# Squared channels: a sum over three chunks moved from TensorE to GpSimd

## The chip, the core and the metric

One NeuronCore of a Trainium2 chip runs the whole program. The time is device time in microseconds of one execution; a run's time is compared with that of other runs as a median. TensorE (PE) does matrix multiplications, VectorE (DVE), ScalarE (ACT) and GpSimd (POOL) work element by element, and SyncE (SP) issues most DMAs. Each engine works through its own instructions in program order, and semaphores tie the engines together.

## The reference, cut to what matters

An audio tower of one layer: patches are embedded, a Mamba-2 block with its residual follows, and then a mixture of three experts of which one is taken per sequence. The change lies in the gated norm at the end of the Mamba-2 block:

```python
y = ys.transpose(1, 0, 2, 3) + D[None, None, :, None] * xh
y = y.reshape(b, l, D_INNER)                                   # D_INNER = 384
g = y * jax.nn.silu(z)
g = g * jax.lax.rsqrt(jnp.mean(g * g, -1, keepdims=True) + EPS) * rms_w
return g @ W_out + x
```

The input is 64 sequences of 256 samples with 128 features. A sequence gives 31 patches; all values are float32.

## The kernel before

Stage one embeds and runs the Mamba-2 block. It takes 8 groups of 8 sequences; a group is two tiles (`j` = 0, 1) of 4 sequences, which is T = 124 tokens each, so 248 tokens (`T2`). The 384 inner channels lie on the partitions in NC = 3 chunks of 128, tokens along the free dimension. Stage two sorts the sequences by expert, gathers their rows by GpSimd's indirect DMAs, and runs the two layers of the chosen expert in 18 tiles.

Stage one is a software pipeline, its order written out by hand in one `body(g)` for each engine. Body `g` of every engine holds the embedding of group `g`, the projection, convolution and step sizes of group `g - 1`, the scan, gating and output projection of group `g - 2`, and the store of the rows of group `g - 3`. Bodies 0 to 9 are run. An engine stands at any wait until its semaphore has come, with all that follows it in its program queued behind.

What the change and the steps of the prediction touch:

- VectorE's `gating_y` and `gating_z` (L1171, L1180) make `gated` [128, 3, 248]. ScalarE squares it into `gsq` of the same shape (L1008, semaphore `a_sq`).
- TensorE's `emit(u)` first multiplies `gated` by `W_out` (L1515) and then, after `a_sq`, sums `gsq` over the channels with `gsq` as the stationary operand and a column of ones as the moving one (L1520): two tiles by three chunks, each float32 matmul showing as two records with a weight load each. The sum goes to two columns of the bank of the projection, VectorE makes `msq` of them (L1251), and GpSimd the reciprocal root `rrms` (L861), which scales the rows `hrow` (L1262).
- After `emit`, TensorE transposes the next input (L1381) and starts the next body with `prepare`: products of `CT` and `BC` (L1460), then the decays `deceye` against `same` (L1467), then transposes (L1474).
- GpSimd makes `dteye` (L897) and `deceye` (L905) of group `g - 1` at the end of its body. `dteye` waits for the step sizes `dt`, which VectorE computes in small steps between the steps of the convolution (L1241: three for each of four chunks, `acc` and `taps` both in SBUF). `deceye` waits for the decay `dec`, which ScalarE takes from `dtA` (VectorE, L1226, L1229).
- Ahead of `dteye` in GpSimd's body stand `root_b` and `skip_factors` of group `g`; `scale` (L815, L816) multiplies and adds tiles of 192 columns; L849 and L852 split the experts' weights.

The lines of GpSimd's body next to the place of the edit:

```python
                if live(g - 1):
                    q = g - 1
                    st = Steps(pool, p_dt, 2, q)
                    pool.wait_ge(v_sp, SP * q + SP_DT)
```

Of the kernel before, what the change touches and what calls it, by code (L numbers as in the profile page):

```python
# [27 lines left out]
ALU = mybir.AluOpType  # L28
# [11 lines left out]
def need(eng, s, n):  # L40

    if isinstance(n, int) and n <= 0:
        return
    eng.wait_ge(s, n)
# [23 lines left out]
def audio_tower(nc, x, tok_W, tok_b, tok_gamma, tok_beta, ln_w, ln_b, W_in, conv_w, conv_b, dt_bias,  # L68
                A_log, D, rms_w, W_out, Wg, W1, b1, W2, b2, out):
    NSEQ, S, F = x.shape  # L70
    DM, KP = tok_W.shape
# [5 lines left out]
    T = SB * NP  # L77
# [4 lines left out]
    NC = DI // 128  # L82
# [22 lines left out]
    with ctx:  # L105
        def sb(name, shape, dt=F32, stack=ctx):
            return stack.enter_context(nc.sbuf_tensor(name, shape, dt))

        def sem(name):
            return ctx.enter_context(nc.semaphore(name))  # L110
# [10 lines left out]
        ones = sb("ones", [128, 128])  # L121
# [116 lines left out]
        gsq = sb("gsq", [128, NC, T2], stack=one)  # L238
# [27 lines left out]
        bP = (bank[4], bank[5])  # L266
# [50 lines left out]
        t_y = sem("t_y")  # L317
        v_gate = sem("v_gate")
        a_sq = sem("a_sq")
        t_out = sem("t_out")  # L320
        v_o = sem("v_o")
        p_o = sem("p_o")
# [366 lines left out]
        def live(g):  # L689

            return not isinstance(g, int) or 0 <= g < NG
# [83 lines left out]
        def _(pool):  # L775
            gp = nc.gpsimd
# [25 lines left out]
            def root_a(q, j):  # L802

                st = Steps(pool, p_ln[j], LNP, q)
                pool.wait_ge(v_emb, EMB * (2 * q + j) + EMB_STAT)
                st.then(gp.tensor_tensor(rs0[:, j, 0:1], mv0[:, j, 1:2], eps[0:T, 0:1], ALU.add))
                st.did(gp.tensor_tensor(rs0[:, j, 1:2], rs0[:, j, 0:1], neg_half[0:T, 0:1], ALU.pow))
                assert st.n == LNP_RS0

            def scale(q, j):  # L810

                st = Steps(pool, p_ln[j], LNP, q)
                st.n = LNP_RS0
                pool.wait_ge(v_ln[j], VLN * q + VLN_H0)
                st.then(gp.tensor_tensor(h0[:, j, :], h0[:, j, :], gamma[:, :], ALU.mult))  # L815
                st.did(gp.tensor_tensor(h0[:, j, :], h0[:, j, :], beta[:, :], ALU.add))  # L816
                assert st.n == LNP_H0

            def root_b(q, j):

                st = Steps(pool, p_ln[j], LNP, q)
                st.n = LNP_H0
                pool.wait_ge(v_ln[j], VLN * q + VLN_STAT)
                need(pool, a_skip, 2 * (q - 1) + j + 1)
                st.then(gp.tensor_tensor(rs1[:, j, 0:2], mv1[:, j, 1:2].broadcast_to((T, 2)), var_k[0:T, :],
                                         ALU.mult))
                st.then(gp.tensor_tensor(rs1[:, j, 0:2], rs1[:, j, 0:2], var_c[0:T, :], ALU.add))  # L830
                st.did(gp.tensor_tensor(rs1[:, j, 2:4], rs1[:, j, 0:2], neg_half[0:T, :], ALU.pow))
                assert st.n == LNP_RS1

            def skip_factors(q, j):

                st = Steps(pool, p_ln[j], LNP, q)
                st.n = LNP_RS1
                st.settle()  # L840
                st.did(gp.tensor_tensor(rs1[:, j, 4:5], rs1[:, j, 2:3], ones[0:T, 0:1], ALU.add))
                st.then(gp.tensor_tensor(rs1[:, j, 5:6], rs1[:, j, 2:3], mv1[:, j, 0:1], ALU.mult))
                st.did(gp.tensor_tensor(rs1[:, j, 5:6], rs1[:, j, 5:6], minus_one[0:T, :], ALU.mult))
                assert st.n == LNP_SKIP

            def split_experts(i):

                pool.wait_ge(a_w1, 2 * i + 2)
                gp.tensor_tensor(W1l[:, ds(i * FF, FF)], w1raw[:, :],  # L849
                                 W1h[:, ds(i * FF, FF)].bitcast(F32), ALU.subtract).then_inc(p_w1, 1)  # L850
                chunks = ds(i * (FC // 2), FC // 2)
                gp.tensor_tensor(W2s[:, chunks, DM:2 * DM], w2raw[:, :, :],  # L852
                                 W2s[:, chunks, 0:DM].bitcast(F32), ALU.subtract).then_inc(p_w1, 1)

            def body(g):
                if live(g - 1):
                    scale(g - 1, 1)
                    root_b(g - 1, 1)
                if live(g - 3):
                    pool.wait_ge(v_o, OV * (g - 3) + OV_MS)  # L860
                    gp.tensor_tensor(rrms[:, :], msq[:, :], neg_half[0:T, :], ALU.pow).then_inc(p_o, 1)  # L861
                if live(g - 2):

                    u = g - 2
                    pool.wait_ge(v_mix, 4 * u + 3)
                    need(pool, t_y, 2 * u)
                    gp.tensor_tensor(
                        mix[:, 1, :, :].rearrange("p h (n q) -> p h n q", q=SB),
                        score[:, 1, :].rearrange("p (n q) -> p n q", q=SB).unsqueeze(1)
                        .broadcast_to((T, H, NP, SB)),  # L870
                        prod[:, H:2 * H, :].unsqueeze(3).broadcast_to((T, H, NP, SB)),
                        ALU.mult).then_inc(p_mix, 1)
                if live(g - 1):
                    skip_factors(g - 1, 1)
                if not isinstance(g, int) or 2 <= g < NG - 1:
                    split_experts(g - 2)
                elif g == NG - 1:
                    split_experts(PIECES - 1)
                if live(g - 3):
                    u = g - 3  # L880
                    st = Steps(pool, p_o, PO, u)
                    st.n = PO_RR
                    pool.wait_ge(v_o, OV * u + OV_STAT)
                    st.then(gp.tensor_tensor(var2[:, :], mv2[:, :, 1], eps[0:T, :], ALU.add))
                    st.did(gp.tensor_tensor(hrow[:, :, DM + 1], var2[:, :], neg_half[0:T, :], ALU.pow))
                if live(g):
                    root_a(g, 0)
                    scale(g, 0)
                    root_b(g, 0)
                    skip_factors(g, 0)  # L890

                if live(g - 1):
                    q = g - 1
                    st = Steps(pool, p_dt, 2, q)
                    pool.wait_ge(v_sp, SP * q + SP_DT)
                    need(pool, v_mix, 4 * (q - 1) + 3)
                    st.did(gp.tensor_tensor(dteye[:, :, :],  # L897
                                            eye[:, :].unsqueeze(1).broadcast_to((T, 2 * H, NP)),
                                            dt[:, :].unsqueeze(2).broadcast_to((T, 2 * H, NP)), ALU.mult))
                if live(g):  # L900
                    root_a(g, 1)
                if live(g - 1):
                    pool.wait_ge(a_dt, 3 * q + 3)
                    need(pool, t_sd, 4 * (q - 1) + 2)
                    st.did(gp.tensor_tensor(deceye[:, :, :],  # L905
                                            eye[:, :].unsqueeze(1).broadcast_to((T, 2 * H, NP)),
                                            dec[:, :].unsqueeze(2).broadcast_to((T, 2 * H, NP)), ALU.mult))
            bodies(pool, body, 3, NG - 1, NG + 2)
            stage_two_pool(pool)

# [450 lines left out]
        def _(pe):  # L1361
            te = nc.tensor

            pe.wait_ge(p_ident, 2)
            for c in range(2):
                pe.wait_ge(c_wt[c], 16)
                for r in range(PL // 2):
                    for t in range(2):
                        by_tap = wtraw[:, c, :].rearrange("p (f t) -> p t f", t=PL)
                        last = te.transpose(bank[r][:, (2 * t + c) * DH:(2 * t + c + 1) * DH],  # L1370
                                            by_tap[:, 2 * r + t, :], ident[0:DH, 0:DH])
# [136 lines left out]
            def emit(u):  # L1508

                if isinstance(u, int) and u == 0:  # L1510
                    pe.wait_ge(v_wo, NC + 1)
                pe.wait_ge(v_gate, 4 * u + 4)
                for j in range(2):
                    for c in range(NC):
                        te.matmul(bP[0][0:T, j * DM:(j + 1) * DM], gated[:, c, j * T:(j + 1) * T],  # L1515
                                  WO[:, c, :], start=(c == 0), stop=(c == NC - 1))
                pe.wait_ge(a_sq, u + 1)
                for j in range(2):
                    for c in range(NC):
                        last = te.matmul(bP[0][0:T, 2 * DM + j:2 * DM + j + 1],  # L1520
                                         gsq[:, c, j * T:(j + 1) * T], ones[:, 0:1],
                                         start=(c == 0), stop=(c == NC - 1))
                last.then_inc(t_out, 1)

            def body(g):
# [69 lines left out]
```

## Time and profile before

| | us |
|---|---|
| median of 3 runs | 392.44 |
| lowest and highest of them | 391.38, 394.78 |
| the profiled execution, own time | 390.18 |
| its span in the trace | 388.0 |
| busy: PE, DVE, ACT, POOL | 329.8, 242.0, 173.3, 197.1 |

The span runs from the first to the last recorded instruction; 2.2 us of the execution lie around it. Stage one ends at about 268 us of the span with the last averages, and stage two starts its first gather at about 280 us. The profiled execution was 2.3 us faster than the median.

### The profile page before, as it was taken

The page shows a single profiled execution, that of the slowest core. Times are in us where ns is not written, and L with a number is a line of the kernel's source. Part 1 is how long each engine was busy: PE and PEld are TensorE (multiplying, and loading weights), DVE is VectorE, ACT ScalarE, POOL GpSimd, SP SyncE. Part 2 cuts the span into 40 slices and gives each one's busy share as a digit, 9 for nine tenths or more (in the row PEclk, how much of TensorE's full clock was granted, in tenths as well). Part 3 has the DMA queues.
Part 4 walks back from the last instruction along what each step waited for, and adds up shares of the span by engine and source line. Part 5 has one row for each costly group of instructions (what it writes and reads, how often), then busy time and mean ns, then how long its engine had stood idle before and what let it go on. Part 6 is the DMA issues. An engine that isn't in the chain of part 4 may idle for free.

```text
span 388.0 us, 8936 instructions
## 1 busy us (share of the span) xinstructions
PE 329.8 (85%) x2600; PEld 314.9 (81%) x2601; DVE 242.0 (62%) x724; ACT 173.3 (45%) x373; POOL 197.1 (51%) x353
## 2 busy tenths in 40 slices
PE   2849997999999999999999699572149999999992
PEld 2849897999999989999999599472039999999992
DVE  1705587979979977879799765615225544554531
ACT  1702465675764755847637446000024443344430
POOL 2003537558558476486594711300354676767533
PEclk9987999999999989999999755765559999999998
DMA  7731114041050320410200000000111111111000
GB/s 206 197 108 57 57 35 144 2 122 57 23 175 3 96 101 5 128 63 10 77 3 26 4 13 16 2 18 10 39 32 32 34 40 40 32 28 35 20 19 21
DMA packets 16618, 20.64 MB, mean 53 GB/s; under 512 B 7047, under 2 KB 12821, under 8 KB 16397
## 3 DMA queue, kind: packets, MB, share of 16 engines
q1 hardware_dynamic: 12556, 17.15, 14.8%
q0 software_dynamic: 4032, 3.12, 3.3%
q8 instruction: 16, 0.26, 0.3%
q14 instruction: 14, 0.11, 0.1%
HBM read 16.83 MB, written 3.25 MB: 52 GB/s over the span
## 4 chain that ended last, share of the span: by engine, by line
PE 51%; DVE 15%; POOL 9%; DMA 9%; issue 8%; SPq 5%; ACT 1%; POOLq 1%; DVEq 0%
PE bank L614 10%; DMA hid<-hrow 6%; PE bank L1449 5%; PE bank L1396 4%; PE bank L1400 3%; PE bank L1398 3%; DVE acc L1241 3%; PE bank L640 3%; PE bank L642 3%; PE bank L644 3%; PE bank L654 3%; SPq L714 3%; PE bank L1515 2%; PE bank L1488 2%; PE bank L1381 2%
## 5 line engine op out<-in xcount | busy, mean ns | idle before, releaser
L1396 PE MATMUL bank<-WT,xTh 128*124 128x192 f32 x256 | 71.7, 280 | 0.0
L1398 PE MATMUL bank<-WT,xTh 128*124 128x192 f32 x256 | 70.4, 275 | 0.0
L1400 PE MATMUL bank<-WT,xTl 128*124 128x192 f32 x256 | 70.4, 275 | 0.0
L1396 PEld LDWEIGHTS bank<-WT,xTh 128*124 128x124 f32 x256 | 49.4, 193 | 0.0
L1398 PEld LDWEIGHTS bank<-WT,xTh 128*124 128x124 f32 x256 | 49.3, 193 | 0.0
L1400 PEld LDWEIGHTS bank<-WT,xTl 128*124 128x124 f32 x256 | 49.1, 192 | 0.0
L1241 DVE SCALAR_TENSOR_TENSOR acc<-taps,cw,acc 128x240 f32<-128x240 f32 (+2 forms) x96 | 44.5, 464 | 3.9 <-ACT acc L978 3.9
L1449 PE MATMUL bank<-xnh,WIh 96*128 96x248 f32 x112 | 33.7, 301 | 0.0
L1449 PE MATMUL bank<-xnl,WIh 96*128 96x248 f32 x112 | 33.0, 295 | 0.0
L1449 PE MATMUL bank<-xnh,WIl 96*128 96x248 f32 x112 | 32.9, 294 | 0.0
L426 POOL DMA_INDIRECT rows<-hid,idg x18 | 26.2, 1456 | 11.9 <-issue 11.9
L640 PE MATMUL bank<-W2s,hTh 128*124 x108 | 29.6, 274 | 2.4 <-DVE hTl L578 1.7
L437 POOL DMA_INDIRECT out<-res,ids x18 | 24.6, 1367 | 13.4 <-issue 13.4
L472 ACT ACTIVATE hTh<-bank 128x372 fp32r<-128x372 f32 x36 | 15.3, 478 | 32.4 <-PE bank L654 32.4
L642 PE MATMUL bank<-W2s,hTh 128*124 x108 | 29.4, 272 | 0.0
L644 PE MATMUL bank<-W2s,hTl 128*124 x108 | 29.2, 270 | 0.0
L614 PE MATMUL bank<-W1h,bTh 96*124 x72 | 28.1, 390 | 0.5 <-issue 0.5
L457 ACT ACTIVATE hg<-bank 124x384 f32<-124x384 f32 x36 | 17.7, 492 | 20.3 <-PE bank L614 20.3
L1381 PE MATMUL bank<-ident,xraw 128*128 128x128 f32 x128 | 19.8, 305 | 7.5 <-DVE xTl L1063 7.5
L614 PE MATMUL bank<-W1h,bTl 96*124 x72 | 25.0, 347 | 0.0
L614 PE MATMUL bank<-W1l,bTh 96*124 x72 | 24.9, 346 | 0.0
L1381 PEld LDWEIGHTS bank<-ident,xraw 128*128 128x128 f32 x128 | 16.4, 160 | 9.2 <-DMA xraw<-in_x 6.4
(193 smaller groups left out, 922.7 us busy)
## 6 DMA issues: line engine op xcount, KB each, us to landing
xraw<-in_x SPq DMA_DIRECT2D x16, 512.0 KB, 4.8
w1raw<-in_L_ffn_W SPq DMA_DIRECT2D x6, 288.0 KB
w2raw<-in_L_ffn_W SPq DMA_DIRECT2D x6, 288.0 KB, 4.7
wtraw<-in_L_tok_W SPq DMA_DIRECT2D x2, 768.0 KB, 7.1
hid<-hrow SPq DMA_DIRECT2D x16, 94.0 KB
wiraw<-in_L_attn_W_in SPq DMA_DIRECT2D x1, 676.5 KB, 11.8
CT<-BC SPq DMA_DIRECT2D x8, 62.0 KB, 4.9
woraw<-in_L_attn_W_out SPq DMA_DIRECT2D x1, 288.0 KB
```

Source lines behind the costliest of these rows:

```text
L426: gp.indirect_dma_start(out=rows[:, p, :], out_offset=None, in_=hid, in_offset=bass.IndirectOffsetOnAxis(ap=idg[:, p:p + 1], axis=0), boun ...
L437: gp.indirect_dma_start(out=out_rows, out_offset=bass.IndirectOffsetOnAxis(ap=ids[:, p:p + 1], axis=0), in_=res[:, p, :], in_offset=None, ...
L614: last = te.matmul(eU[f][0:T, 0:FH], a[0:k, par, c * T:(c + 1) * T], b[0:k, w], start=(n == 0), stop=(n == 5))
L640: te.matmul(eD[p][0:T, 0:DM], hTh[:, p, c * T:(c + 1) * T], high, start=(c == 0), stop=False)
L642: te.matmul(eD[p][0:T, 0:DM], hTh[:, p, c * T:(c + 1) * T], rest, start=False, stop=False)
L644: last = te.matmul(eD[p][0:T, 0:DM], hTl[:, p, c * T:(c + 1) * T], high, start=False, stop=(c == FC - 1))
L1241: st.did(ve.scalar_tensor_tensor(a[:, :, back * SB:T], p[:, :, 0:T - back * SB], cw[:, i, TAPS - 1 - back:TAPS - back], a[:, :, back * SB: ...
L1381: last = te.transpose(bT[h][:, r * 128:(r + 1) * 128], xraw[:, j, (4 * h + r) * F:(4 * h + r + 1) * F], ident[:, :])
L1396: te.matmul(bE[0:T, 0:DM], hi[:, t % ST, w], WT[:, t, 0:DM], start=(t == 0), stop=False)
L1398: te.matmul(bE[0:T, 0:DM], hi[:, t % ST, w], WT[:, t, DM:2 * DM], start=False, stop=False)
L1400: last = te.matmul(bE[0:T, 0:DM], lo[:, t % ST, w], WT[:, t, 0:DM], start=False, stop=(t == PL - 1))
L1449: last = te.matmul(bIn[i][:, 0:T2], w[:, c, col:col + 128], a[:, c, :], start=(n == 0), stop=(n == 5))
```

## The change

GpSimd gets a new step in its body, ahead of `dteye`: it waits for the squares of group `g - 2` and adds chunks 1 and 2 onto chunk 0 of `gsq`, 248 columns of 128 partitions each, with a wait on its own semaphore `p_sq` after each addition. TensorE waits for the second addition in place of the squares, and sums chunk 0 alone over the partitions: one matmul a tile and not three.

```diff
+        p_sq = sem("p_sq")
...
+                if live(g - 2):
+                    u = g - 2
+                    sq = Steps(pool, p_sq, NC - 1, u)
+                    pool.wait_ge(a_sq, u + 1)
+                    for c in range(1, NC):
+                        sq.then(gp.tensor_tensor(gsq[:, 0, :], gsq[:, 0, :], gsq[:, c, :], ALU.add))
                 if live(g - 1):
                     q = g - 1
                     st = Steps(pool, p_dt, 2, q)
...
-                pe.wait_ge(a_sq, u + 1)
+                pe.wait_ge(p_sq, (NC - 1) * (u + 1))
                 for j in range(2):
-                    for c in range(NC):
-                        last = te.matmul(bP[0][0:T, 2 * DM + j:2 * DM + j + 1],
-                                         gsq[:, c, j * T:(j + 1) * T], ones[:, 0:1],
-                                         start=(c == 0), stop=(c == NC - 1))
+                    last = te.matmul(bP[0][0:T, 2 * DM + j:2 * DM + j + 1], gsq[:, 0, j * T:(j + 1) * T],
+                                     ones[:, 0:1], start=True, stop=True)
                 last.then_inc(t_out, 1)
```

## Rows read from the trace of the kernel before

**Rows 1.** The page's busy time of each engine: us, share, instructions.

```profile
PE 329.8 (85%) x2600; PEld 314.9 (81%) x2601; DVE 242.0 (62%) x724; ACT 173.3 (45%) x373; POOL 197.1 (51%) x353
```

**Rows 2.** Tile gsq, TensorE: min/median/max ns, first and last start.

```profile
L1520 PE MATMUL bank<-ones,gsq x96: 167/247/346, 83.6 to 259.2; 128*124 128x1 f32 x96
```

**Rows 3.** Chain of work that ended last, bodies 4 and 5: start us, us, what.

```profile
137.74 0.81 POOL deceye L905
...
163.47 1.20 PE bank L1520 x12
```

**Rows 4.** Timeline of body 5, ScalarE, GpSimd and VectorE: start us, us, engine, line.

```profile
158.97 0.81 ACT L1008 ACTIVATE gsq<-gated 128x744 f32<-128x744 f32 x1
...
162.46 0.81 POOL L897 TENSOR_TENSOR dteye<-eye,dt 124x372 f32<-124x372 f32 x1 [2.75 <-DVE dt L1222]
...
161.64 0.45 DVE L1241 SCALAR_TENSOR_TENSOR acc<-taps,cw,acc 128x224 f32<-128x224 f32 x1
...
162.56 0.73 DVE L1226 TENSOR_TENSOR dtA<-dt,rate 124x12 f32<-124x12 f32 x1
```

**Rows 5.** Groups by line, GpSimd: busy us, mean ns, idle before.

```profile
L852 POOL TENSOR_TENSOR W2s<-w2raw,W2s 128x576 f32 (+1 forms) x6 | 8.5, 1412 | 0.0
```

**Rows 6.** Timeline, VectorE and GpSimd, same instructions beside each other and apart.

```profile
65.18 2.26 DVE L1144 TENSOR_TENSOR mix<-score,prod 124x744 f32<-124x744 f32 x1
...
90.47 0.93 DVE L1144 TENSOR_TENSOR mix<-score,prod 124x744 f32<-124x744 f32 x1
...
181.02 0.21 DVE L1206 RECIPROCAL dtw<-dtw 124x12 f32<-124x12 f32 x1
...
181.15 0.64 DVE L1241 SCALAR_TENSOR_TENSOR acc<-taps,cw,acc 128x224 f32<-128x224 f32 x1
...
65.07 1.57 POOL L867 TENSOR_TENSOR mix<-score,prod 124x744 f32<-124x744 f32 x1 [0.46 <-DVE prod L1133]
...
166.38 0.59 POOL L816 TENSOR_TENSOR h<-h,beta 124x192 f32<-124x192 f32 x1
...
180.78 0.77 POOL L816 TENSOR_TENSOR h<-h,beta 124x192 f32<-124x192 f32 x1
```

**Rows 7.** Timeline, GpSimd's deceye of bodies 5 and 6.

```profile
164.71 0.81 POOL L905 TENSOR_TENSOR deceye<-eye,dec 124x372 f32<-124x372 f32 x1
...
190.88 0.80 POOL L905 TENSOR_TENSOR deceye<-eye,dec 124x372 f32<-124x372 f32 x1
```

**Rows 8.** Timeline, TensorE's deceye product that follows emit of bodies 2 to 7.

```profile
86.49 0.89 PE L1467 MATMUL bank<-deceye,same 124*124 124x372 f32 x2
...
112.49 0.89 PE L1467 MATMUL bank<-deceye,same 124*124 124x372 f32 x2
...
138.68 1.31 PE L1467 MATMUL bank<-deceye,same 124*124 124x372 f32 x2 [0.28 <-POOL deceye L905]
...
166.15 0.89 PE L1467 MATMUL bank<-deceye,same 124*124 124x372 f32 x2
...
191.97 0.89 PE L1467 MATMUL bank<-deceye,same 124*124 124x372 f32 x2
...
216.94 1.08 PE L1467 MATMUL bank<-deceye,same 124*124 124x372 f32 x2 [0.45 <-POOL deceye L905]
```

**Rows 9.** Windows of 2 us: PE, PEld, DVE, ACT, POOL busy, granted clock, DMA, GB/s.

```profile
60.00:62.00 2.00, 0.71 (x3) 0.44 (x4) 0.85 (x1) 1.10 (x3) 1.74 (x3) 1.00 0.94 307
...
138.00:140.00 2.00, 1.72 (x8) 0.94 (x7) 0.66 (x1) 0.49 (x2) 1.72 (x3) 0.75 0.33 109
140.00:142.00 2.00, 2.00 (x11) 2.00 (x11) 1.74 (x7) 1.19 (x3) 0.90 (x3) 0.50 0.42 168
```

**Rows 10.** Chain of work that ended last, bodies 8 and 9.

```profile
241.87 1.20 PE bank L1520 x12
...
250.66 11.30 DMA hid<-hrow
```

**Rows 11.** Timeline of body 9, VectorE.

```profile
262.08 0.74 DVE L1262 SCALAR_TENSOR_TENSOR hrow<-bank,rrms,skip 124x192 f32<-124x192 f32 x2 [2.46 <-DMA hid<-hrow]
```

## The prediction

> **What bounds the kernel now.** I read the page's busy times first: TensorE has work on it for 85% of the span, GpSimd for 51% [rows 1]. That is an average over two stages, and the change lies in stage one alone, so the next view is the chain of work that ended last, bodies 2 to 9. It changes its engine: in body 4 it runs through GpSimd and VectorE (`deceye` is one of its pieces), in body 5 through TensorE, the sums of squares among it [rows 3]. So neither engine bounds stage one; two loops of nearly the same length do. One is TensorE's own work. The other runs over VectorE and GpSimd, through the convolution, `dt`, `dteye`, `dec` and `deceye`, back to TensorE.
>
> They meet at TensorE's product with `deceye`. Where TensorE stands waiting there, the product starts 0.14 us after `deceye` ends (137.74 + 0.80 = 138.54, start at 138.68) [rows 3, 8]. In bodies 5 and 6 `deceye` plus 0.14 would be 165.66 and 191.82, and the product starts at 166.15 and 191.97 [rows 7, 8]: TensorE is the later one by 0.49 and 0.15 us. Of the other four products shown, two have a wait for `deceye` written on them, and by the timeline the remaining two also start within 0.13 us of its end. What TensorE saves ahead of this point is worth 0.49 and 0.15 us in two bodies, and nothing in the other four.
>
> **What is removed.** L1520 has 96 records for 8 groups, 12 for each [rows 2]; the chain has the 12 at 1.20 us, 0.10 us each [rows 3, 10]. Four stay, so 8 x 0.10 = 0.8 us of TensorE go in each of 8 bodies, 6.4 us in all. Of these:
> - Bodies 2 to 7: 0.49 + 0.15 = 0.64 us, by the paragraph above. The rest turns into a longer wait for `deceye`.
> - Body 8: the 1.20 us stand on the chain, which goes on over the rows of group 6 to their store [rows 10]. The chain stays on TensorE past the sums, so no `deceye` is late there. 0.8 us.
> - Body 9: VectorE's last `hrow` waits 2.46 us until 262.0 for the store of the rows before, 11.30 us long from 250.66 [rows 10, 11]. The sums of the last group are hidden under it. Nothing; but the store itself moves up with body 8.
>
> Together 1.4 us gained.
>
> **What is added on GpSimd.** Two additions of 248 columns. The same kind of instruction takes 0.59 us for 192 columns and 1.41 for 576 [rows 5, 6], so (1412 - 590) / 384 = 2.14 ns a column, and 0.59 + 56 x 0.00214 = 0.71 us for 248. Two and the hand-over between them are 1.5 us. When can they run? In body 5 the squares end at 158.97 + 0.81 = 159.78, and GpSimd stands idle for 2.75 us until 162.46, when `dteye` starts [rows 4]. They end by about 161.4, before `dteye`, and before TensorE comes to the sums at 163.47 [rows 3]. On GpSimd and for the new wait of TensorE I put them at nothing; the cover is an idle stretch, and it leaves 1.0 us for `dteye` and 2.0 us for TensorE. What is queued behind the new wait is `dteye`, `root_a` and `deceye`, whose readers are VectorE's scan and TensorE's product. If the cover were gone, each us would go onto `deceye`.
>
> **What the additions do to VectorE.** In that same stretch VectorE works without a gap on the last two chunks of the convolution and the step sizes between them, and GpSimd waits for their end. The trace shows that the two engines hold each other up. The mix product on VectorE takes 0.93 us, and 2.26 us in the one body where GpSimd's product of 1.57 us starts 0.11 us ahead of it [rows 6]: 1.33 us lost, which puts the release at 65.18 + 1.33 = 66.51, or 1.44 us after GpSimd's start, 0.13 us before its end. The product of 12 columns beside `dteye` takes 0.73 us [rows 4]. And a step of the convolution itself, with both inputs in SBUF, takes 0.64 us in place of 0.45 beside GpSimd's addition of 192 columns, which for its part takes 0.77 in place of 0.59 [rows 4, 6].
>
> From that last pair comes the price. GpSimd's addition was held 0.18 us, to 180.96, until VectorE's step before had let go; VectorE's step got through at 181.15 + 0.19 = 181.34. So an addition of 0.59 us keeps VectorE out for 0.38 us, 0.2 us less than its length; one of 0.71 us for 0.5. VectorE's next step would have been due some 0.06 us after the hand-over (its next instruction, a reciprocal that isn't held up, starts at 181.02) [rows 6], which leaves 0.45 us lost for each addition, 0.9 us for both. From below: if each falls where VectorE does something that it doesn't disturb, as the reciprocal at 181.02, about 0.3 us each, 0.6. From above: the whole 0.71 less 0.13 us, as for the mix product, 0.58 each, rounded to 1.2. I take 0.9, since its row is the very instruction. Here a gain is excluded: nothing on VectorE gets shorter.
>
> The Trainium skill has a rule that speaks against the change. The page "SBUF — State Buffer", section "SBUF: two separate sides", says that VectorE and GpSimd share one pair of SBUF ports under an exclusive lock, held for a whole instruction, and that a VectorE instruction with two SBUF inputs is among those that need it. By that rule taken literally each addition would cost 0.71 us and both 1.4, and the sum below would be 6 x 1.4 - 1.4 = +7.0 us. The rows above agree that one waits for the other, but release VectorE 0.13 to 0.2 us ahead of the end.
>
> **Is VectorE's loss on the path?** `dt` and the last chunk end later by 0.9 us, and `dteye`, `dtA`, `dec`, `root_a` and so `deceye` with them; by the timeline no idle time lies between, apart from that in which an engine picks up a semaphore. So `deceye` is 0.9 us late in bodies 2 to 7, six bodies. In body 8 VectorE's convolution is over when the squares are, and `deceye` isn't on the chain; in body 9 nothing runs beside the additions. 6 x 0.9 = 5.4 us.
>
> **The sum.** +5.4 - 0.64 - 0.8 = +4.0 us: 390.18 + 4.0 = 394.2 for an execution like the profiled one, and 392.44 + 4.0 = 396.4 for the median, which lies 2.3 us above it. With 0.6 and 1.2 us for the hold-up it is +2.2 and +5.8.
>
> **The granted clock.** TensorE now comes 0.8 us earlier to a `deceye` that is 0.9 us later, so it stands 1.7 us more in each of six bodies. In body 4 a wait of 0.28 us was enough to be followed by the half clock: 0.75 granted, then 0.50, while it was busy with transposes and small products before [rows 8, 9]. That body's product is 27.47 us before the next, the one of bodies 2 to 3 is 26.00 [rows 8]: a dip costs some 1.4 us. Ahead of body 2's turn of this loop, though, TensorE was busy for only 0.71 of 2 us, and the clock stayed full [rows 9]. I count none more in the forecast, and three more as a rival.
>
> **The rivals, and their chances.**
> - Forecast, 0.47: VectorE is held up, one dip as before. 396.4, own range 394.6 to 398.2. A little over half of it lies above 1%.
> - More dips, 0.18: the longer wait brings the half clock into three bodies more, 3 x 1.4 = 4.2. 400.6. For it speaks body 4, against it the window that kept its full clock.
> - The additions fall into VectorE's gaps, 0.25: only the 1.4 us gained remain. 391.0. For it speaks that both loops shift against each other from body to body; against it the row of the convolution step. It decides where the loss is under 0.25 us a body (6 x 0.25 = 1.5).
> - The whole 6.4 us come off, 0.06: `deceye` follows TensorE's projection of the same body, so if the VectorE loop had air, both would move up. 386.0. Against it: four products of six already wait for `deceye`.
> - The change doesn't do what it is for since the sums come late, 0.04: the additions end over 2.0 us later than reckoned, held up by VectorE in their turn, and TensorE waits for `p_sq`. At 1 us a body on top of the forecast 402.4. GpSimd's longest hold-up shown is 0.18 us.
>
> About 1%, 3.9 us, is what a measurement of this kernel can tell from no change. Slower by more: 0.26 of the forecast's 0.47, and the second and fifth, 0.48. Faster by more: the fourth and a little of the third, 0.07. Within: 0.45. The range reaches from the third rival to the second, 391.0 to 400.6, widened by 0.4 us below for the medians' own spread; outside lie the fourth and fifth and the tails, under 0.2.
>
> **What would show it.** Right: L1520 with 32 records; convolution steps of 0.6 to 0.9 us between the squares and `dt`; waits for `deceye` on all of bodies 2 to 7, about 1.7 us longer; a distance of 26.9 us between the products of bodies 2 and 3; GpSimd's wait ahead of `dteye` cut to under 1.5 us. Wrong: unchanged convolution steps, or steps held up while `deceye` comes no later against TensorE; a wait of TensorE before L1520; half clock in body after body.

## The result, and the profile after

| | before | changed |
|---|---|---|
| median, us | 391.91 (4 runs) | 400.68 (4 runs) |
| lowest and highest, us | 389.03, 394.78 | 397.32, 401.81 |
| ratio, 95% interval | | 1.0233 (1.018 to 1.0286) |
| the profiled execution, its span, us | 390.18, 388.0 | 401.81, 399.7 |

The changed kernel is slower by 8.8 us, where 4.0 were forecast. Timed again on another chip it had a median of 398.23 us (6 runs) against 391.55 (16 runs), 6.7 us more, with a ratio of 1.0159 (1.0122 to 1.0196). Medians are of all runs, while the ratios, here and below, compare only runs in the faster of the two states in which this program runs, so they differ a little from the medians' quotients. The first median lies 0.1 us above the range, the second inside it; both are above the forecast.

The page's busy times, which answer to [rows 1]:

```profile
PE 328.7 (82%) x2536; PEld 312.4 (78%) x2537; DVE 244.6 (61%) x724; ACT 173.1 (43%) x373; POOL 207.6 (52%) x369
```

TensorE has 64 instructions fewer and yet 1.1 us less busy time, not 6.4: what went was made up for by work at half the clock. GpSimd has 16 instructions more. Tile `gsq`, min/median/max ns, as [rows 2]:

```profile
L1526 PE MATMUL bank<-ones,gsq x32: 167/247/346, 85.0 to 266.8; 128*124 128x1 f32 x32
...
L898 POOL TENSOR_TENSOR gsq<-gsq x16: 706/742/932, 82.2 to 263.9; 128x248 f32<-128x248 f32 x16
```

Timeline of body 5, the stretch of [rows 4]: ScalarE's squares, GpSimd's additions and `dteye`, and VectorE's steps beside them (start, length):

```profile
163.91 0.81 ACT L1015 ACTIVATE gsq<-gated 128x744 f32<-128x744 f32 x1
...
164.80 1.55 POOL L898 TENSOR_TENSOR gsq<-gsq 128x248 f32<-128x248 f32 x2
168.56 0.81 POOL L904 TENSOR_TENSOR dteye<-eye,dt 124x372 f32<-124x372 f32 x1 [2.20 <-DVE dt L1229]
...
164.27 0.46 DVE L1248 SCALAR_TENSOR_TENSOR acc<-taps,cw,acc 128x240 f32<-128x240 f32 x1
164.65 0.16 DVE L1221 SCALAR_TENSOR_TENSOR dtw<-dtw 124x12 f32<-124x12 f32 x1
164.76 1.02 DVE L1248 SCALAR_TENSOR_TENSOR acc<-taps,cw,acc 128x232 f32<-128x232 f32 x1
165.70 0.68 DVE L1221 SCALAR_TENSOR_TENSOR dtw<-dtw 124x12 f32<-124x12 f32 x1
166.31 0.44 DVE L1248 SCALAR_TENSOR_TENSOR acc<-taps,cw,acc 128x224 f32<-128x224 f32 x1
```

Each of the two additions holds up one step of VectorE: a step of the convolution takes 1.02 us in place of 0.46, the small step after it 0.68 in place of 0.16. From the start of the squares to `dt` it takes 3.93, 4.17, 4.50, 4.40, 4.50 and 3.80 us in bodies 2 to 7, by the timeline, where the kernel before took 3.27, 3.55, 3.54, 3.24, 3.55 and 3.48.

TensorE's products with `deceye` in bodies 2 to 7, as [rows 8]:

```profile
88.67 1.47 PE L1474 MATMUL bank<-deceye,same 124*124 124x372 f32 x2 [1.61 <-POOL deceye L912]
...
116.63 0.89 PE L1474 MATMUL bank<-deceye,same 124*124 124x372 f32 x2 [1.02 <-POOL deceye L912]
...
143.77 1.59 PE L1474 MATMUL bank<-deceye,same 124*124 124x372 f32 x2 [1.02 <-POOL deceye L912]
...
171.76 0.88 PE L1474 MATMUL bank<-deceye,same 124*124 124x372 f32 x2 [1.02 <-POOL deceye L912]
...
198.79 1.60 PE L1474 MATMUL bank<-deceye,same 124*124 124x372 f32 x2 [0.87 <-POOL deceye L912]
...
227.08 0.89 PE L1474 MATMUL bank<-deceye,same 124*124 124x372 f32 x2 [0.87 <-POOL deceye L912]
```

Every one now waits. The products of bodies 2, 4 and 6 take 1.47 to 1.60 us, the others 0.88 or 0.89: behind these three waits the granted clock is at its lower level of 1.2 GHz. The chain of work that ended last, from body 8 on, as [rows 10]:

```profile
248.29 4.04 PE bank L1522 x12
252.33 0.56 PE bank L1526 x4
...
260.48 11.36 DMA hid<-hrow
...
297.77 2.28 PE bank L615 x6
```

**Where the 11.7 us of span came from.** The loop's pace is best read as the distance between successive `deceye` products. From body 1's (61.29 us before, 61.11 after) to body 7's (216.94 and 227.08) it is 155.65 us before and 165.97 after, 10.3 more. The store of rows comes 9.8 us later (250.66, 260.48), so body 8 gave back 0.3. Stage two's first up-projection comes 9.8 us later too (288.01 by the chain of before, 297.77), and the rest of stage two took 1.9 us more: it starts at half clock in both, until about 292 us before and 307 after.

### The profile page after: what moved, and what is told of

Its sections match the earlier page's. It is cut to its first block, busy times and chain, and to the rows that moved or that the text cites. A ratio compares the mean times of both kernels' runs of the same rounds, so it can differ in the third digit from the quotient of the medians.

```text
span 399.7 us, 8832 instructions
## 1 busy us (share of the span) xinstructions
PE 328.7 (82%) x2536; PEld 312.4 (78%) x2537; DVE 244.6 (61%) x724; ACT 173.1 (43%) x373; POOL 207.6 (52%) x369
## 4 chain that ended last, share of the span: by engine, by line
PE 46%; DVE 14%; POOL 12%; issue 10%; DMA 8%; SPq 5%; ACT 2%; POOLq 1%; DVEq 1%; ACTq 0%
PE bank L615 10%; DMA hid<-hrow 6%; DVE acc L1248 4%; PE bank L641 3%; PE bank L1456 3%; PE bank L1403 3%; PE bank L1405 3%; PE bank L1407 3%; PE bank L643 3%; PE bank L645 3%; PE bank L655 3%; SPq L715 3%; POOL rs L832 2%; PE bank L1495 2%; PE bank L1474 2%
## 5 line engine op out<-in xcount | busy, mean ns | idle before, releaser
L1403 PE MATMUL bank<-WT,xTh 128*124 128x192 f32 x256 | 73.0, 285 | 0.0
L1405 PE MATMUL bank<-WT,xTh 128*124 128x192 f32 x256 | 71.7, 280 | 0.0
L1407 PE MATMUL bank<-WT,xTl 128*124 128x192 f32 x256 | 71.4, 279 | 0.0
L1403 PEld LDWEIGHTS bank<-WT,xTh 128*124 128x124 f32 x256 | 50.7, 198 | 0.0
L1405 PEld LDWEIGHTS bank<-WT,xTh 128*124 128x124 f32 x256 | 50.6, 198 | 0.0
L1407 PEld LDWEIGHTS bank<-WT,xTl 128*124 128x124 f32 x256 | 50.4, 197 | 0.0
L1248 DVE SCALAR_TENSOR_TENSOR acc<-taps,cw,acc 128x240 f32<-128x240 f32 (+2 forms) x96 | 46.1, 480 | 6.0 <-ACT acc L985 6.0
L1388 PE MATMUL bank<-ident,xraw 128*128 128x128 f32 x128 | 18.8, 294 | 8.3 <-DVE xTl L1070 8.3
L615 PE MATMUL bank<-W1l,bTh 96*124 x72 | 25.7, 356 | 0.0
L641 PEld LDWEIGHTS bank<-W2s,hTh 128*124 128x124 f32 x108 | 20.2, 187 | 4.3 <-issue 4.0
```

Source lines behind the costliest of these rows:

```text
L615: last = te.matmul(eU[f][0:T, 0:FH], a[0:k, par, c * T:(c + 1) * T], b[0:k, w], start=(n == 0), stop=(n == 5))
L641: te.matmul(eD[p][0:T, 0:DM], hTh[:, p, c * T:(c + 1) * T], high, start=(c == 0), stop=False)
L1248: st.did(ve.scalar_tensor_tensor(a[:, :, back * SB:T], p[:, :, 0:T - back * SB], cw[:, i, TAPS - 1 - back:TAPS - back], a[:, :, back * SB: ...
L1388: last = te.transpose(bT[h][:, r * 128:(r + 1) * 128], xraw[:, j, (4 * h + r) * F:(4 * h + r + 1) * F], ident[:, :])
L1403: te.matmul(bE[0:T, 0:DM], hi[:, t % ST, w], WT[:, t, 0:DM], start=(t == 0), stop=False)
L1405: te.matmul(bE[0:T, 0:DM], hi[:, t % ST, w], WT[:, t, DM:2 * DM], start=False, stop=False)
```

## The experiments

"Loop" below is the sum of the six distances from body 1's product with `deceye` to body 7's; an "undisturbed distance" is one without half clock, read at the same place of the loop in each kernel: from body 4's product to body 5's where nothing else is said.

### Which part costs: the additions, their width, or the missing sums

`adds_beside`: GpSimd makes two additions, but into a scratch tile that nobody uses, and TensorE sums three chunks as before.

```diff
+                    for c in range(2):
+                        sq.then(gp.tensor_tensor(gsum[:, :], gsq[:, c, :], gsq[:, c + 1, :], ALU.add))
...
+                    need(act, p_sq, 2 * u)
```

> GpSimd makes the two additions of 248 columns into a scratch tile that nobody reads, at the place of the change; TensorE sums three chunks as before. Theory 1 (the additions hold VectorE up, and deceye with it): convolution steps between the squares and dt lengthen by 0.8 us a group in six bodies as in the changed kernel, 4.7 us less 0.6 of air, and with some half clock more +4 to +9 us, a ratio of 1.010 to 1.023. Theory 2 (what TensorE saves turns into a wait and the half clock, and the additions cost little): TensorE saves nothing here, so under +2 us, a ratio below 1.005.

`one_chunk_alone`: no additions; TensorE sums chunk 0 alone, so chunks 1 and 2 are left out of the norm.

```diff
-                    for c in range(NC):
-                        last = te.matmul(bP[0][0:T, 2 * DM + j:2 * DM + j + 1],
-                                         gsq[:, c, j * T:(j + 1) * T], ones[:, 0:1],
-                                         start=(c == 0), stop=(c == NC - 1))
+                    last = te.matmul(bP[0][0:T, 2 * DM + j:2 * DM + j + 1], gsq[:, 0, j * T:(j + 1) * T],
+                                     ones[:, 0:1], start=True, stop=True)
```

> TensorE sums chunk 0 alone (chunks 1 and 2 are left out of the mean square), GpSimd adds nothing. The prediction's bookkeeping: 0.64 us in bodies 5 and 6 and 0.8 in body 8, -1.4 us, ratio 0.996. Theory 2 (clock): TensorE's wait for deceye grows by 0.8 us in six bodies, the half clock follows more often, +2 to +5 us, ratio 1.005 to 1.013.

`narrow_adds`: the whole change with every wait, but the additions cover 8 of the 248 columns, and so leave most of chunks 1 and 2 out.

```diff
-                        sq.then(gp.tensor_tensor(gsq[:, 0, :], gsq[:, 0, :], gsq[:, c, :], ALU.add))
+                        sq.then(gp.tensor_tensor(gsq[:, 0, 0:8], gsq[:, 0, 0:8], gsq[:, c, 0:8], ALU.add))
```

> The whole change, but each addition covers 8 columns of 248 (the others leave chunks 1 and 2 out of the mean square). The waits and TensorE's saving are those of the change. Theory 1: an addition of some 0.2 us keeps VectorE out for nearly nothing, so the time is that of one chunk alone, within 1 us, and near before. Rival (the wait of GpSimd on the squares and TensorE's on GpSimd are the cost): as the changed kernel, +9 us.

`one_add_beside`: as `adds_beside`, with `range(1)` for `range(2)`.

> One addition of 248 columns into a scratch tile in place of two; TensorE unchanged. Theory 1 (each addition keeps VectorE from about one step of the convolution): the time from the squares to dt is 0.48 us longer and not 0.96, the distance of two deceye products without a dip 26.6 us between 26.15 and 27.13, the whole run 2 to 4 us above before. Rival (the wait for the squares or a fixed cost of GpSimd there is what counts): as with two additions, +6 us.

| | median, us (runs) | before beside it | ratio, 95% |
|---|---|---|---|
| adds_beside | 399.56 (6) | 393.59 (11) | 1.0156 (1.0104 to 1.0208) |
| one_chunk_alone | 389.14 (6) | 393.59 (11) | 0.9891 (0.985 to 0.9933) |
| narrow_adds | 388.62 (6) | 393.59 (11) | 0.9869 (0.9822 to 0.9916) |
| one_add_beside | 396.3 (10) | 392.99 (29) | 1.0097 (1.0046 to 1.0148) |

The products of bodies 4 and 5 give the price. `one_chunk_alone`:

```profile
139.12 0.89 PE L1467 MATMUL bank<-deceye,same 124*124 124x372 f32 x2 [1.01 <-POOL deceye L905]
...
165.27 0.88 PE L1467 MATMUL bank<-deceye,same 124*124 124x372 f32 x2 [1.00 <-POOL deceye L905]
```

`one_add_beside`:

```profile
140.52 0.89 PE L1476 MATMUL bank<-deceye,same 124*124 124x372 f32 x2 [0.76 <-POOL deceye L913]
...
167.16 0.89 PE L1476 MATMUL bank<-deceye,same 124*124 124x372 f32 x2 [0.73 <-POOL deceye L913]
```

`adds_beside`:

```profile
143.19 0.88 PE L1476 MATMUL bank<-deceye,same 124*124 124x372 f32 x2 [1.01 <-POOL deceye L913]
...
170.32 0.88 PE L1476 MATMUL bank<-deceye,same 124*124 124x372 f32 x2 [1.01 <-POOL deceye L913]
```

The distance is 26.15, 26.64 and 27.13 us with no, one and two additions: 0.49 us for each, 0.98 for both. The squares come 3.55, 4.03 and 4.51 us ahead of `dt` in these bodies, a step of 0.48 for each, so VectorE's loss reaches TensorE whole. In `one_add_beside` it is again one step of the convolution that carries it (beside it one that was let alone):

```profile
160.72 0.94 DVE L1250 SCALAR_TENSOR_TENSOR acc<-taps,cw,acc 128x232 f32<-128x232 f32 x1
...
161.70 0.45 DVE L1250 SCALAR_TENSOR_TENSOR acc<-taps,cw,acc 128x224 f32<-128x224 f32 x1
```

With narrow additions the distance is 26.14, as without any, though every semaphore and wait of the change is there. They last 0.20 us:

```profile
L898 POOL TENSOR_TENSOR gsq<-gsq x16: 199/204/273, 81.4 to 252.5; 128x8 f32<-128x8 f32 x16
```

So it is GpSimd's reading and writing of the full width that costs, not the hand-overs. Whether an instruction of full length that reads nothing costs as much was to be asked with memsets of 680 columns in place of the additions (`clears_beside`); that kernel gave no time, and the question stays open.

And the six matmuls less in each tile pair? The distance of 26.15 us is the same with four records (`one_chunk_alone`), with six (`rounded_squares`, below) and with all twelve: `tail_filled` (below) is the kernel before up to body 8, and its profile has no half clock in the loop. Its products of bodies 4 and 5:

```profile
137.79 0.89 PE L1470 MATMUL bank<-deceye,same 124*124 124x372 f32 x2 [0.27 <-POOL deceye L905]
...
163.94 0.89 PE L1470 MATMUL bank<-deceye,same 124*124 124x372 f32 x2 [0.24 <-POOL deceye L905]
```

Both wait for `deceye`, and so does that of body 6 (0.16 us). The two kernels without the cost of the additions gain 1.1 and 1.3%, more than the 1.4 us (0.35%) of the prediction; a second timing of `one_chunk_alone` put it lower.

### Repeated side by side

The change and its two parts were timed once more on one chip, against 16 runs of the kernel before (391.55 us).

> The changed kernel once more, now beside the two halves of the change on one chip. If the halves simply add up (additions beside 1.0156, one chunk alone 0.9891), its ratio is 1.005, +2 us. If what TensorE saves turns into a wait and into half clock once VectorE is late (theory 3), it is no faster than the additions beside: 1.016 to 1.025, half-clock time 90 us or more.

> The additions beside, TensorE unchanged, again: 1.016, distances of 27.13 us. Theory 3 says that it loses less than or as much as the change; the prediction's bookkeeping says that it loses 1.4 us more.

> One chunk alone, again (chunks 1 and 2 are left out of the mean square): 0.989 if the first result was no matter of the chip, 0.996 by the bookkeeping.

Measured: the change 398.23 us, 1.0159 (1.0122 to 1.0196); the additions beside 398.92 us, 1.019 (1.0139 to 1.0241); one chunk alone 389.59 us (11 runs), 0.9949 (0.9914 to 0.9985). The change is no faster than the additions without their use. By these times alone the two parts could still add up, 1.019 x 0.9949 = 1.014 against 1.0159. The traces say more. What they add is that the two reach the same time over different stretches: `adds_beside` has no dip in bodies 2 to 6, but its clock falls ahead of body 7's product and stays low through body 8, where the distance to the next product is 28.56 us in both its profiles against 26.36 and 25.52 in the change.

### The granted clock

Body 4 in the change, TensorE, behind the projection, and the same stretch in `adds_beside`:

```profile
139.62 0.49 PE L1526 MATMUL bank<-ones,gsq 128*124 128x1 f32 x4
...
142.06 0.69 PE L1467 MATMUL bank<-CT,BC 64*124 64x124 f32 x4 [1.01 <-DVE means L1166]
...
145.15 1.49 PE L1481 MATMUL bank<-ident,xs 128*124 128x128 f32 x6
```

```profile
139.04 1.36 PE L1529 MATMUL bank<-ones,gsq 128*124 128x1 f32 x12
...
141.49 0.69 PE L1469 MATMUL bank<-CT,BC 64*124 64x124 f32 x4 [0.16 <-DVE means L1168]
...
143.91 0.82 PE L1483 MATMUL bank<-ident,xs 128*124 128x128 f32 x6
```

Windows of the 4.2 us ahead of the `deceye` product and the 2 us behind it (PE, PEld, DVE, ACT, POOL busy, granted clock, DMA). The change in bodies 3, 4 and 5:

```profile
112.43:116.63 4.20, 3.02 (x24) 2.60 (x22) 3.26 (x13) 3.31 (x6) 2.34 (x4) 1.00 0.68 213
116.63:118.63 2.00, 2.00 (x14) 1.70 (x15) 0.54 (x4) 0.67 (x2) 1.18 (x2) 1.00 0.61 213
139.57:143.77 4.20, 2.17 (x19) 1.75 (x17) 3.17 (x13) 3.31 (x6) 2.34 (x4) 0.96 0.70 209
143.77:145.77 2.00, 2.00 (x5) 1.32 (x6) 0.56 (x4) 0.00 (x0) 1.18 (x2) 0.50 0.27 111
167.56:171.76 4.20, 2.80 (x22) 2.38 (x21) 3.17 (x13) 3.31 (x6) 2.34 (x4) 1.00 0.67 202
```

Body 4 of `adds_beside`, and of `one_chunk_alone`:

```profile
138.99:143.19 4.20, 3.03 (x26) 2.61 (x25) 3.17 (x13) 3.31 (x6) 2.34 (x4) 1.00 0.50 156
143.19:145.19 2.00, 2.00 (x14) 1.70 (x15) 0.56 (x4) 0.67 (x2) 1.18 (x2) 1.00 0.56 211
```

```profile
134.92:139.12 4.20, 3.14 (x25) 2.72 (x23) 3.18 (x13) 3.31 (x6) 2.33 (x4) 1.00 0.68 199
139.12:141.12 2.00, 2.00 (x14) 1.70 (x15) 0.55 (x4) 0.67 (x2) 1.18 (x2) 1.00 0.60 240
```

With the 0.9 us of sums gone and VectorE late, TensorE comes too early to the product of `CT` and stands 1.01 us there, then 1.02 us at `deceye`: it is busy for 2.17 of the 4.2 us, where it is for 3.03 with the additions alone and 3.14 with the missing sums alone. Then its clock is 0.50, and the six transposes (L1481, L1483) take 1.49 us in place of 0.82. In this body the removed work turned into a wait ahead of a wait. Body 6 has the same two waits (1.07 and 0.87 us); body 2 has one alone, of 1.61 us at `deceye`, and there too the clock falls behind it.

The same rows suggest why it is every second body in this profile. Behind a dip TensorE runs late, and so stands less ahead of the next product: 3.02 us busy in body 3, 2.80 in body 5, and the clock stays full. With its delay worked off it is early again in bodies 4 and 6 (2.17 and, by the same view, 2.25). The repeated profile doesn't keep to this to the end: it has half clock behind body 6's product and behind body 7's as well (1.60 us each).

To try whether it is the standing, eight products of 248 columns were put ahead of the product of `CT` in every group, into a bank that is overwritten next; once with the change, once without:

```diff
+                for _ in range(8):
+                    te.matmul(bX[0:T, 0:T2], WT[:, 0, 0:T], WT[:, 1, 0:T2], start=True, stop=True)
```

> The whole change, and 8 more products of 248 columns a group on TensorE (their result is overwritten), where it waits for deceye anyway. Theory 3 (the half clock that follows the longer wait is half of the loss): the half-clock time falls from 94 us towards 80 us, fewer distances over 27.2 us, and the run is 2 to 5 us faster than the changed kernel, 396 to 399. Rival (the hold-up is all, the clock is chance): the same as changed or 1 us slower by the products of body 8.

> The kernel before with the same 8 products a group. Theory 3: they cost 0.85 us less 0 to 0.6 us of air a group where TensorE is the later one, up to +5 us, and give back what the half clock took, some 1 to 4 us: within 2 us of before. Rival: no clock effect, +4 to +7 us.

The filled change: 397.26 us (6 runs), 1.0149 (1.0087 to 1.0211). The filled kernel before: 393.51 us (12 runs), 1.0063 (1.0021 to 1.0105), both against 392.99 us (29 runs). In the filled change's profile there is no half clock in the loop, and the product of body 4 doesn't wait and takes 0.89 us:

```profile
141.00 1.17 PE L1467 MATMUL bank<-WT 128*124 128x248 f32 x8 [0.98 <-DVE means L1166]
...
142.72 0.89 PE L1476 MATMUL bank<-deceye,same 124*124 124x372 f32 x2
```

Its distances are 26.24, 26.95, 27.13, 27.11, 27.19 and 26.21, in sum 160.83 us, 6.1 more than the loop at full clock (154.76, below): the hold-up and little else. Mean over the runs that the ratios use, the time at half clock (twice the span times what the mean clock lacks of 1) is 77.5 us; it is 93.5 and 95.6 us in the two timings of the change, 81.9 in the kernel before beside the filled change and 82.7 beside the second timing. So filling the wait takes the dips away. (The total alone doesn't show where the half clock lies: it is 93.3 and 90.8 us in the two timings of `adds_beside` too.) In time the filled change isn't told apart from the change (1.0149 against 1.0159 and 1.0233, with overlapping intervals), though its loop is 5.1 and 3.7 us shorter than in the change's first and second profile: body 1's product comes 1.3 and 1.7 us later, and the distance behind body 7's product is 27.64 us, where theirs is 26.36 and 25.52. Why isn't shown. In the kernel before the filling costs 0.6%.

`rounded_squares` takes TensorE's work away in another manner, with no additions: squares and ones are stored rounded for single-pass matmuls, so the sums of squares have the precision of that type, and six records a group remain.

```diff
-        gsq = sb("gsq", [128, NC, T2], stack=one)
+        gsq = sb("gsq", [128, NC, T2], F32R, one)
...
-                                         gsq[:, c, j * T:(j + 1) * T], ones[:, 0:1],
+                                         gsq[:, c, j * T:(j + 1) * T], ones_r[:, 0:2],
```

> No additions on GpSimd; the squares and the ones are stored in the rounded format of the other products (fp32r), so that each sum is one pass and not two: 6 records a group in place of 12. If TensorE's saving is worth what one chunk alone gave (-4.4 us for 8 of 12 records), 6 of 12 give -3 us or more, 390; by the prediction's bookkeeping (0.49, 0.15 and 0.6 us) -1.2 us.

```profile
L1527 PE MATMUL bank<-ones_r,gsq x48: 247/247/458, 85.2 to 260.4; 128*124 128x2 f32 x48
```

392.32 us (12 runs) against 392.99 (29), 1.001 (0.9965 to 1.0056): TensorE's saving without the additions is worth nothing that can be measured. Its profile has no half clock in the loop, so its six distances, 25.19, 26.00, 26.18, 26.15, 26.07 and 25.17, are the loop at full clock: 154.76 us. With twelve records and the clock full the kernel before has the same 25.20, 26.00 and 26.19, and `tail_filled` 25.19, 25.99, 26.18, 26.15 and 26.07.

### Half clock in bodies 8 and 9

Two windows of the kernel before from its body 8 (columns as above), and the same unused products put there, so that TensorE stands less:

```profile
222.00:230.00 8.00, 6.83 (x44) 6.40 (x44) 4.29 (x15) 3.25 (x8) 2.90 (x6) 0.50 0.03 8
230.00:238.00 8.00, 8.00 (x41) 8.00 (x41) 7.71 (x28) 6.55 (x16) 0.81 (x1) 0.50 0.10 27
```

```diff
+                if isinstance(u, int) and u == NG - 2:
+                    for _ in range(8):
+                        te.matmul(bX[0:T, 0:T2], WT[:, 0, 0:T], WT[:, 1, 0:T2], start=True, stop=True)
...
+            def busy(n):
+
+                for _ in range(n):
+                    te.matmul(bE[0:T, 0:T2], WT[:, 0, 0:T], WT[:, 1, 0:T2], start=True, stop=True)
...
+                if isinstance(g, int) and g == NG:
+                    pe.wait_ge(v_emb, EMB * (2 * NG - 1) + EMB_READ)
+                    busy(24)
...
+                if isinstance(g, int) and g == NG:
+                    busy(10)
+                if isinstance(g, int) and g == NG + 1:
+                    busy(30)
```

> The kernel before with products whose result is overwritten or not read, in bodies 8 and 9 alone, where TensorE waits for the last groups and then works at the half clock: 8 ahead of deceye, 24 and 10 in body 8, 30 in body 9. If the half clock is what makes the end of stage one long, the projection of body 8 (9.2 us) runs at full clock in 4.9, the last two output projections in 2 us each, and the run is 4 to 8 us faster, 385 to 389, faster than both kernels. Rival: the products come in TensorE's way or the clock falls all the same: 0 to +3 us.

> The whole change in the kernel whose bodies 8 and 9 are filled (0.981 of before without the change). The tail now runs at full clock in either, so that what is left of the change is bodies 2 to 7. Theory 1, hold-up of 0.97 us in six bodies: +5.8 us less 0.8 in body 8, +5, a ratio of 0.994 to 0.996. With theory 3 on top (one to three half-clock stretches more in the loop, 0.85 to 1.4 us each): +6 to +9, 0.996 to 1.004. Rival (most of the change's loss sat in the tail at half clock): +2 us or less, 0.986 or less.

`tail_filled`, the kernel before with this: 384.31 us (6 runs) against 391.55 (16), 0.9809 (0.9764 to 0.9854), the fastest version tried and a little faster than was expected. Body 8 runs at full clock, and the distance from body 7's product to body 8's falls from 26.68 to 20.80 us:

```profile
216.00:224.00 8.00, 7.87 (x79) 7.34 (x78) 7.12 (x21) 3.04 (x6) 6.42 (x11) 1.00 0.01 3
224.00:232.00 8.00, 5.92 (x52) 5.66 (x51) 7.06 (x28) 7.16 (x18) 0.00 (x0) 1.00 0.10 25
```

The change with the same filling: 395.05 us (12 runs) against 392.6 (17), 1.0076 (1.0034 to 1.0117), above everything that was expected. With the tails alike, the change costs 2.7% by the two ratios (1.0076 / 0.9809), and in the profiles 391.6 less 380.9 = 10.7 us of span. Of these 9.7 arise in the loop (164.85 against 155.18). Distance by distance, that is six hold-ups of 0.97 us, 5.8, and behind bodies 2, 4 and 6 another 0.97, 0.84 and 1.96 us, 3.8; behind body 1, where this profile of the change has no half clock, only 0.1 is left. The windows around body 4's product show the dip once more:

```profile
138.48:142.68 4.20, 2.15 (x19) 1.73 (x17) 3.18 (x13) 3.31 (x6) 2.33 (x4) 0.97 0.72 213
142.68:144.68 2.00, 2.00 (x5) 1.32 (x6) 0.56 (x4) 0.00 (x0) 1.18 (x2) 0.50 0.25 102
```

All three profiles of the change (first, again, tail filled) have half clock behind the waits of bodies 2, 4 and 6. Neither the two profiles of `adds_beside` and the two of one chunk alone, nor those of one addition, narrow additions, rounded squares and the filled change, have it there. So for bodies 2 to 6 neither VectorE's delay nor TensorE's saving brings the dips by itself; both together do. At body 7 VectorE's delay alone is enough: in both profiles of `adds_beside` that product is at half clock (1.60 us).

## Why the prediction was wrong, step by step

The sign was right, and the size fell short: +4.0 us forecast, +8.8 and +6.7 measured between medians. The profiled pair lies further apart, 11.7 us of span; its terms, by the loop at full clock (154.76 us):

| term | forecast, us | measured, us |
|---|---|---|
| VectorE's hold-up, bodies 2 to 7 | +5.4 | +5.8 |
| TensorE's saving, bodies 5 and 6 | -0.64 | 0 |
| granted clock, dips behind the waits of bodies 2, 4, 6 | 0 | +4.0 |
| dip ahead of the first addition | 0 | +1.4 |
| the kernel before's own dip, which is gone | 0 | -0.9 |
| body 8 | -0.8 | -0.3 |
| start of stage two | 0 | +1.9 |
| up to body 1's product | 0 | -0.2 |
| sum | +4.0 | +11.7 |

The loop's terms are distances less the loop at full clock less the hold-up of 0.97 us (0.95 to 0.98 by the distances behind bodies 2 to 5 of `adds_beside`): 27.96 - 26.00 - 0.97 = 1.0 behind body 2, 27.99 - 26.15 - 0.97 = 0.9 behind body 4, 28.29 - 25.17 - 0.97 = 2.15 behind body 6, and 27.56 - 25.19 - 0.97 = 1.4 behind body 1. The hold-up is six times 0.97, and the kernel before has 155.65 - 154.76 = 0.9 of its own.

- **The step that failed** is the granted clock: "I count none more in the forecast". That TensorE would stand longer was written down, and so was the price of a dip; the rival "More dips" named three more at 4.2 us and came to 400.6. Three came behind the longer waits, at 4.0 us in the first profile, 2.7 in the second and 3.8 with the tails filled, while the kernel before's own dip went. The price of 1.4 us for one was read against another body's distance: by its own, 26.15 at full clock, that dip took 1.3 us, of which 0.9 was left at body 7. The rival got 0.18, and against it stood one window, from 60 to 62 us, in which TensorE was busy for 0.71 us and kept its clock [rows 9]. The same stretch of the changed kernel, ahead of any addition:

```profile
60.00:62.00 2.00, 0.89 (x2) 0.47 (x3) 0.85 (x1) 0.92 (x2) 1.73 (x4) 0.88 0.85 297
62.00:64.00 2.00, 2.00 (x11) 1.93 (x10) 1.48 (x6) 0.89 (x3) 1.10 (x4) 0.50 0.18 68
```

  Busy a little longer there, it lost its clock all the same. The window showed how one execution had gone, and not that such a stretch is safe. This dip is also in the change's second profile, in both of `adds_beside` (1.4 us) and in `one_chunk_alone`, `narrow_adds` and `one_add_beside` (1.1 to 1.2 us), and not in the kernel before, the rounded, the filled or the tail-filled ones, of which two hold the whole change; it stands ahead of the first instruction of GpSimd that the change adds, so the additions didn't make it.
- **The hold-up** was right in place, kind and size: 0.9 forecast, 0.98 measured between undisturbed distances; the row of the convolution step beside an addition [rows 4, 6] gave 0.45 for one, and it is 0.48. The Trainium skill's rule ("SBUF — State Buffer", section "SBUF: two separate sides") has the kind right, an exclusive hold against a VectorE instruction with two inputs in SBUF. Of its size, the whole instruction, the runs show two thirds: 0.48 of 0.72 us. That the sum by that rule taken literally, +7.0 us, lies near the measured 6.7 and 8.8 is luck, as 1.4 us a body stand in it where 0.98 were measured.
- **TensorE's saving in bodies 5 and 6** wasn't there. The 0.49 and 0.15 us by which TensorE came later than `deceye` come right behind the dip of body 4, and at full clock the loop doesn't have them: the distance from body 4's product is 26.15 us with four records, with six and, in `tail_filled`, with twelve, where the products of bodies 4, 5 and 6 wait for `deceye`. The row was read rightly, its cause wasn't asked for. The other 5.2 us off the path were forecast, as was their turning into a wait; that there would be two waits, at `CT` as well as at `deceye`, wasn't.
- **Body 8** gave 0.3 of 0.8 us; the chain shows 0.56 us for its sums in place of 1.20 [rows 10], but 4.04 us for the output products (L1522) ahead of them, where the chain of before has 3.71.
- **Additions and waits** cost nothing on GpSimd and TensorE, as forecast: they end at 166.35, TensorE's sums have no wait on them. Of the signs given, the waits of body 4's products came as said: 1.01 and 1.02 us, where the undisturbed kernel before has 0.27, 1.8 us more. GpSimd's wait ahead of `dteye` is 2.20 us and not under 1.5: `dt` moves back by what VectorE loses, 2.75 - 1.55 + 0.97 = 2.17, which the text had left out. The distance between the products of bodies 2 and 3 is 26.95 in `adds_beside`, where 26.9 was expected, and 27.96 with the dip in the change.
- **The rivals.** That the additions fall into VectorE's gaps is excluded by the distances, that the sums come late by the missing wait, and that the whole saving comes off by `rounded_squares` and by the times of one chunk alone. That "More dips" comes within 0.1 us of the first median is in part luck: in the profiled pair it would make 8.2 us of the 11.7, and the dip ahead of the first addition and the start of stage two are in no rival.

**Open.** Whether the delay behind a dip is all that keeps the next body free of one: that was read from one trace and not tried, and the second doesn't follow it to the end. Why one chunk alone gains 0.5 to 1.1% where the loop explains none of it; its time at half clock is 78 and 77 us where the kernel before beside it has 81 and 83, but why is not shown. Why the clock of `adds_beside` stays low from body 7 to the end of body 8: that is how it and the change come out equal, and no experiment tried it with filled tails. How much of stage two's 1.9 us belongs to the change. What brings the dip ahead of the first addition into some profiles and not into others. Whether an instruction of GpSimd that reads one input or none would hold VectorE up as well.

## What to carry to other kernels

Work handed to GpSimd isn't free because GpSimd is idle: ask what VectorE does in the same stretch, and if it is an instruction with two inputs in SBUF on the critical path, take its loss from a pair of rows with and without a GpSimd instruction beside it. Work taken off TensorE ahead of a wait can buy nothing in the loop, and cost clock: read what TensorE does behind each of its waits, in more than one trace, before a dip is counted at nothing. Where a trace shows one engine late in a single body, ask for the cause first, since an earlier dip may have left it.

## What was not expected of the hardware

- Two waits of 1.0 us, with TensorE busy for 2.17 of 4.2 us around them, were followed by the half clock, in body 4 of all three profiles of the change (2.15 us busy in the other two); with a wait at `deceye` just as long and the other cut to 0.16 us (3.03 us busy) the clock stayed full.
- Filling waits with products that nobody uses made the kernel before 1.9% faster where these stood in bodies 8 and 9 (0.9809), and 0.6% slower where they stood in every group (1.0063); there they also lengthened each undisturbed distance, from 26.15 to 26.75 us.
- GpSimd's additions held VectorE up by much less in proportion when they were short: two of 0.20 us cost nothing (26.14 us), two of 0.72 us cost 0.98.
